# A conditional residual chain on one core: LoRA scaled on A instead of B, a reordered step loop, and an unsplit last product

**Profiler page.** The page is one execution under the profiler, slowest core; times in us unless marked ns, Lnnn a source line. Parts: engine busy times, 40 slices in busy tenths (PEclk is TensorE's granted clock), DMA queues, the critical chain, the costliest instruction groups (busy, mean ns, idle before and its releaser), DMA issues.

```text
span 70.9 us, 1096 instructions
## 1 busy us (share of the span) xinstructions
PE 64.7 (91%) x297; PEld 51.1 (72%) x297; DVE 47.6 (67%) x95; ACT 38.3 (54%) x75; POOL 25.0 (35%) x27
## 2 busy tenths in 40 slices
PE   5929999999999999999999999999999999995940
PEld 5829789878578888886777778777788788862730
DVE  0153533255599979789799797768858577958740
ACT  0715052387798796696566866443565534664200
POOL 4000298007655757696554493000700000000040
PEclk9999999999999999999999999999999999999999
DMA  0599999999997000000000000000000000000115
GB/s 0 110 325 331 286 295 307 271 305 212 307 325 245 23 0 0 5 0 0 0 5 0 0 0 0 0 0 9 0 0 0 0 0 0 0 0 0 54 46 195
DMA packets 8708, 6.48 MB, mean 91 GB/s; under 512 B 1408, under 2 KB 7168, under 8 KB 8704
## 3 DMA queue, kind: packets, MB, share of 16 engines
q1 hardware_dynamic: 8128, 6.23, 29.3%
q10 hardware_dynamic: 576, 0.21, 1.1%
HBM read 5.91 MB, written 0.52 MB: 91 GB/s over the span
## 4 chain that ended last, share of the span: by engine, by line
PE 65%; DVE 12%; ACT 8%; DMA 5%; issue 3%; POOL 2%; DVEq 0%; ACTq 0%; POOLq 0%
PE acc_ps L648 7%; PE up_ps L627 6%; PE up_ps L630 6%; PE gate_ps L627 6%; PE gate_ps L630 6%; PE acc_ps L640 6%; PE up_ps L624 6%; PE acc_ps L641 5%; PE gate_ps L624 5%; ACT h_hi L363 5%; DMA b_nat<-in_L_cond_Bs 5%; DVE up_ps L478 4%; DVE h_lo L494 3%; DVE up_ps L476 2%; POOL w_lo L277 2%
## 5 line engine op out<-in xcount | busy, mean ns | idle before, releaser
L277 POOL TENSOR_TENSOR w_lo<-w_raw,w_hi 128x512 fp32r<-128x512 f32 x15 | 19.4, 1293 | 19.4 <-ACT w_hi L337 12.6
L363 ACT ACTIVATE h_hi<-up_ps 128x512 fp32r<-128x512 f32 x23 | 13.8, 599 | 17.8 <-DVE up_ps L478 11.0
L494 DVE TENSOR_TENSOR h_lo<-up_ps,h_hi 128x512 fp32r<-128x512 f32 x23 | 15.9, 691 | 9.7 <-ACT h_hi L363 9.6
L372 ACT ACTIVATE gelu_g<-gate_ps 128x512 f32<-128x512 f32 x24 | 14.2, 593 | 1.6 <-PE gate_ps L627 1.6
L478 DVE SCALAR_TENSOR_TENSOR up_ps<-up_ps,route_w,gelu_g 128x512 f32<-128x512 f32 x15 | 11.3, 750 | 0.0
L640 PE MATMUL acc_ps<-h_hi,w_hi 128*128 128x512 f32 x24 | 10.0, 415 | 0.8 <-ACT h_hi L360 0.8
L648 PE MATMUL acc_ps<-h_lo,w_hi 128*128 128x512 f32 x24 | 10.3, 429 | 0.1
L627 PE MATMUL up_ps<-x_hi,w_lo 128*128 128x512 f32 x24 | 9.3, 395 | 0.2 <-POOL w_lo L277 0.2
L627 PE MATMUL gate_ps<-x_hi,w_lo 128*128 128x512 f32 x24 | 9.4, 392 | 0.0
L630 PE MATMUL gate_ps<-x_lo,w_hi 128*128 128x512 f32 x24 | 9.4, 392 | 0.0
L641 PE MATMUL acc_ps<-h_hi,w_lo 128*128 128x512 f32 x24 | 9.4, 392 | 0.0
(11 more groups left out here) (93 smaller groups left out, 77.3 us busy)
## 6 DMA issues: line engine op xcount, KB each, us to landing
w_raw<-in_L_cond_skill_gate SPq DMA_DIRECT2D x4, 256.0 KB, 3.4
w_raw<-in_L_cond_skill_up SPq DMA_DIRECT2D x4, 256.0 KB, 3.7
w_raw<-in_L_cond_skill_down SPq DMA_DIRECT2D x4, 256.0 KB, 4.2
gw<-in_L_cond_weight SPq DMA_DIRECT2D x2, 512.0 KB, 6.6
x_nat<-in_x SPq DMA_DIRECT2D x2, 256.0 KB, 4.1
out<-out_sb SPq DMA_DIRECT2D x3, 128.0 KB, 1.7
w_raw<-in_L_cond_shared_gate SPq DMA_DIRECT2D x1, 256.0 KB, 3.2
w_raw<-in_L_cond_shared_up SPq DMA_DIRECT2D x1, 256.0 KB, 4.2
```

What stands on the lines that cost most here:

```text
L277: nc.gpsimd.tensor_tensor(w_lo[:, ws, m], w_raw[:, ws, m], w_hi[:, ws, m].bitcast(F32), ALU.subtract).then_inc(w_lo_ready, 1)
L363: nc.scalar.activation(h_hi[:, s % H_SLOTS], up_ps[s % UPS][:], ACT.Copy).then_inc(h_hi_ready, 1)
L372: nc.scalar.activation(gelu_g[:, s % GELUS], gate_ps[s % GATES][:], ACT.Gelu_apprx_tanh) \
L494: nc.vector.tensor_tensor(h_lo[:, s % H_SLOTS], up_ps[s % UPS][:], h_hi[:, s % H_SLOTS].bitcast(F32), ALU.subtract).then_inc(h_lo_ready, 1)
```

**Timings so far.**

| what | before |
|---|---|
| median of 3 runs | 72.03 us |
| the profiled execution: its time, its span | 72.73 us, 70.9 us |
| TensorE matmul busy | 64.7 us (91%) |
| VectorE busy | 47.6 us (67%) |
| ScalarE busy | 38.3 us (54%) |
| GpSimd busy | 25.0 us (35%) |
| VectorE h_lo (L494), 23 of them, mean | 691 ns, 9.6 us of waits for ScalarE h_hi |
| ScalarE h_hi (L363), 23 of them, mean | 599 ns, 16.7 us of waits for VectorE's product |
| VectorE product (L478), 15 of them, mean | 750 ns |
| weight sum (L460), 14 of them, mean | 480 ns |

**Task.**

```python
def _L0_cond_ref(x, w, W_base, b_base, As, Bs):      # As (8,16,128), Bs (8,128,16)
    out = einsum('btc,oc->bto', x, W_base) + b_base
    h = einsum('btc,erc->bter', x, As)
    return out + einsum('bter,eor,be->bto', h, Bs, w) * (32.0 / 16)
def _gemma_mlp(x, gate_w, up_w, down_w):             # 128 -> 512 -> 128
    return (gelu(x @ gate_w, approximate=True) * (x @ up_w)) @ down_w
# L1: shared mlp, plus the top 2 of 8 skill mlps of each row, weighted by their softmax shares
# L2, L3: x @ ((sum over g of y[b,g] * weight[g]) * mask).T + bias
x = x + L0(x); x = x + L1(x); x = x + L2(x); x = x + L3(x)
```

**Change tried.** Layer 0: `cond` was multiplied into B (two copies, each transposed, then copied out of PSUM); now it is multiplied into A as a scale per partition (`lora_scale`, made by a few small VectorE operations from the identity), and B is transposed once. Row 1's layer 0 weight comes ahead of row 0's product, and filler matmuls (`keep_busy`) are 31 at the start and two pairs later, in place of 24 and one group of four. `a_sb` is loaded on the other queue. Both halves of xT are copied by ScalarE. The first gate products are cut into halves for x1_lo too. In the step loop ScalarE does gelu of step s ahead of h_hi of s-1, and VectorE the product of s ahead of h_lo of s-1; the weight sums come two steps later. The last step's h isn't split: its down product is one fp32 product in two column halves. `output(0, 1)` moves ahead of the last two down products.

```diff
-        SUMS_AT = {s: 2 if s in (7, 9, 11, 13) else 1 for s in range(4, 16)}
-        MASK_AT, X2_AT, FOLD_AT, W23_AT, OUT0_AT = 16, 18, 19, 21, 23
+        SUMS_AT = {s: 2 if s in (10, 12, 14, 16) else 1 for s in range(6, 18)}
+        MASK_AT, X2_AT, FOLD_AT, W23_AT, OUT0_AT = 18, 19, 20, 22, 23
-        BUSY_AT_START = 24 * P
+        BUSY_AT_START = 31 * P
 # GpSimd, ahead of its weight splits
+            pool.wait_ge(lora_a_in, 16)
+            pool.wait_ge(select_step, 4)
+            nc.gpsimd.tensor_tensor(a_w[:, 1], a_sb[:], lora_scale[:, 1:2].to_broadcast([P, D]), ALU.mult) \
+                .then_inc(a_w1_ready, 1)
 # ScalarE
+            nc.scalar.activation(a_w[:, 0], a_sb[:], ACT.Copy, scale=lora_scale[:, 0:1]).then_inc(a_w0_ready, 1)
-            for s in range(STEPS + 1):
+            for s in range(STEPS):
+                act.wait_ge(gate_ready, s + 1)
+                if s >= GELUS:
+                    act.wait_ge(h_ready, s - GELUS + 1)
+                nc.scalar.activation(gelu_g[:, s % GELUS], gate_ps[s % GATES][:], ACT.Gelu_apprx_tanh) \
+                    .then_inc(gelu_done, 1)
                 if s >= 1:
                     h_upper(s - 1)
-                if s < STEPS:
...
 # VectorE, head
+            nc.vector.reduce_sum(own_group[:], ident[:].rearrange("p (a g o) -> p a g o", a=1, o=R), AX_X) \
+                .then_inc(select_step, 1)
+            nc.vector.tensor_tensor(cond_own[:], cond_row[:], own_group[:].to_broadcast([P, B, E]), ALU.mult) \
+                .then_inc(select_step, 1)
-            for b in range(B):
-                nc.vector.tensor_tensor(b_w[:, b], b_nat[:].rearrange("q e (l r) -> q l e r", l=BL),
...
+            nc.vector.reduce_sum(cond_col[:], cond_own[:], AX_X).then_inc(select_step, 1)
+            nc.vector.tensor_scalar(lora_scale[:], cond_col[:], LORA_SCALING, None, ALU.mult).then_inc(select_step, 1)
+            dve.wait_ge(lora_b_in, 16)
+            nc.vector.tensor_copy(b_lr[:], b_nat[:].rearrange("q e (l r) -> q l e r", l=BL)).then_inc(b_lr_ready, 1)
 # VectorE, steps
-            for s in range(STEPS + 1):
+            for s in range(STEPS):
+                h_product(s)
+                if s >= 1:
+                    h_lower(s - 1)
                 if s in SUMS_AT:
                     group_sums(sum(n for t, n in SUMS_AT.items() if t < s), SUMS_AT[s])
-                if s >= 1:
-                    h_lower(s - 1)
-                if s < STEPS:
-                    h_product(s)
 # TensorE, head
             layer0_lora(0)
-            keep_busy(4 * P)
-            layer0_row0()
             layer0_base(1)
             layer0_lora(1)
+            keep_busy(2 * P)
+            layer0_row0()
+            keep_busy(2 * P)
 # TensorE, end
+            def down_last():
+                b, k = UNITS[LAST // NC]
+                ws, c = weight_set(b, k), LAST % NC
+                pe.wait_ge(w_in[ws][2], 16)
+                for half, ts in enumerate(HALVES):
+                    pe.wait_ge(h_ready, LAST + half + 1)
+                    last = mm(acc_ps[b][:, ts], w_raw[:, ws, 2, c * P:(c + 1) * P], h_last[:, ts], start=False,
+                              stop=half == len(HALVES) - 1)
+                last.then_inc(down_done, 1)
+                if s == OUT0_AT + 1:
+                    pe.wait_ge(bias23_ready, 1)
+                    output(0, 1)
+                if s - LAG == LAST:
+                    down_last()
+                else:
+                    down(s - LAG)
-            pe.wait_ge(bias23_ready, 1)
-            output(0, 1)
```

More of the change, by code:

```diff
@@ L83, in cond_resid_kernel @@
         wbase_sb = sb("wbase_sb", [P, D])
-        b_w = sb("b_w", [Q, B, BL, E, R])
-        bT_w = sb("bT_w", [P, B, P])
+        b_lr = sb("b_lr", [Q, BL, E, R])
+        bT = sb("bT", [P, P])
+        a_w = sb("a_w", [P, B, D])
+        own_group = sb("own_group", [P, 1, E])
+        cond_own = sb("cond_own", [P, B, E])
+        cond_col = sb("cond_col", [P, B])
+        lora_scale = sb("lora_scale", [P, B])
         w0_eff = sb("w0_eff", [P, B, P])
@@ L132, in cond_resid_kernel @@
         busy_ps = acc_ps[1]
-        bT_ps = [misc_ps, up_ps[1]]
+        bT_ps = misc_ps
         xT_ps = [[gate_ps[0], gate_ps[1]], [acc_ps[1], acc_ps[1]]]
@@ L157, in cond_resid_kernel @@
         xT_ps_ready = sem("xT_ps_ready")
-        xT_by_dve = sem("xT_by_dve")
-        xT_by_act = sem("xT_by_act")
-        b_w_ready = sem("b_w_ready")
+        xT_ready = sem("xT_ready")
+        b_lr_ready = sem("b_lr_ready")
         bT_ps_ready = sem("bT_ps_ready")
-        bT_w_ready = sem("bT_w_ready")
+        bT_ready = sem("bT_ready")
+        select_step = sem("select_step")
+        a_w0_ready = sem("a_w0_ready")
+        a_w1_ready = sem("a_w1_ready")
         w0_ps_ready = sem("w0_ps_ready")
@@ L227, in _ @@
             sp.dma_start(x_nat[:, 0], x_v[0]).then_inc(x_in[0], 16)
-            sp.dma_start(a_sb[:], lora_a.rearrange("e r c -> (e r) c")).then_inc(lora_a_in, 16)
             sp.dma_start(w_raw[:, 0, 0], shared_gate).then_inc(w_in[0][0], 16)
@@ L317, in _ @@
                           cond.rearrange("b e -> (b e)").partition_broadcast(P)).then_inc(condrow_in, 16)
+            act.dma_start(a_sb[:], lora_a.rearrange("e r c -> (e r) c")).then_inc(lora_a_in, 16)
             act.dma_start(wbase_sb[:], w_base).then_inc(wbase_in, 16)
@@ L322, in _ @@
             nc.scalar.activation(tiny[:, 1:2], tiny[:, 0:1], ACT.Gelu_apprx_tanh)
[L324 to L333, removed]
+            act.wait_ge(lora_a_in, 16)
+            act.wait_ge(select_step, 4)
+            nc.scalar.activation(a_w[:, 0], a_sb[:], ACT.Copy, scale=lora_scale[:, 0:1]).then_inc(a_w0_ready, 1)
+            for half in range(2):
+                ts = slice(half * T // 2, (half + 1) * T // 2)
+                act.wait_ge(xT_ps_ready, half + 1)
+                nc.scalar.activation(xT[:, ts], xT_ps[0][half][:, ts], ACT.Copy).then_inc(xT_ready, 1)
             def w_split(s, m):
@@ L345, in x1_upper @@
                                          bias=bias0[:, 0:1]).then_inc(x1_hi_ready, 1)
-            weight_lora(1)
-            act.wait_ge(xT_ps_ready, 2)
-            nc.scalar.activation(xT[:, T // 2:], xT_ps[0][1][:, T // 2:], ACT.Copy).then_inc(xT_by_act, 1)
             x1_upper(0)
+            act.wait_ge(topk_step, B + 1)
+            nc.scalar.activation(top_tanh[:], top_dif[:], ACT.Tanh, scale=0.5).then_inc(top_tanh_ready, 1)
             act.wait_ge(w_hi_ready, 2)
@@ L399, in _ @@
         def _(dve):
+            dve.wait_ge(ident_ready, 2)
+            nc.vector.reduce_sum(own_group[:], ident[:].rearrange("p (a g o) -> p a g o", a=1, o=R), AX_X) \
+                .then_inc(select_step, 1)
             dve.wait_ge(condrow_in, 16)
+            dve.wait_ge(select_step, 1)
+            nc.vector.tensor_tensor(cond_own[:], cond_row[:], own_group[:].to_broadcast([P, B, E]), ALU.mult) \
+                .then_inc(select_step, 1)
             for b in range(B):
                 nc.vector.max(top_val[:, b], cond_row[:, b]).then_inc(topk_step, 1)
-            dve.wait_ge(lora_b_in, 16)
-            for b in range(B):
-                nc.vector.tensor_tensor(b_w[:, b], b_nat[:].rearrange("q e (l r) -> q l e r", l=BL),
-                                        cond_row[0:Q, b].rearrange("q (a e c) -> q a e c", a=1, c=1)
-                                        .to_broadcast([Q, BL, E, R]), ALU.mult).then_inc(b_w_ready, 1)
+            dve.wait_ge(select_step, 2)
+            nc.vector.reduce_sum(cond_col[:], cond_own[:], AX_X).then_inc(select_step, 1)
             dve.wait_ge(topk_step, B)
@@ L411, in _ @@
                 .then_inc(topk_step, 1)
+            dve.wait_ge(select_step, 3)
+            nc.vector.tensor_scalar(lora_scale[:], cond_col[:], LORA_SCALING, None, ALU.mult).then_inc(select_step, 1)
+            dve.wait_ge(lora_b_in, 16)
+            nc.vector.tensor_copy(b_lr[:], b_nat[:].rearrange("q e (l r) -> q l e r", l=BL)).then_inc(b_lr_ready, 1)
             for b in range(B):
                 nc.vector.max_index(top_idx[:, b], top_val[:, b], cond_row[:, b]).then_inc(topk_step, 1)
+            dve.wait_ge(bT_ps_ready, 1)
+            nc.vector.tensor_copy(bT[:].rearrange("p (q l) -> p l q", l=BL),
+                                  bT_ps[:, 0:P].rearrange("p (l q) -> p l q", l=BL)).then_inc(bT_ready, 1)
             def layer0_weight(b):
@@ L417, in layer0_weight, with w_upper, x1_lower @@
                 nc.vector.tensor_tensor(w0_eff[:, b], w0_ps[b][:, 0:P], ident[:], ALU.add).then_inc(w0_ready, 1)
-            dve.wait_ge(xT_ps_ready, 1)
-            nc.vector.tensor_copy(xT[:, 0:T // 2], xT_ps[0][0][:, 0:T // 2]).then_inc(xT_by_dve, 1)
             layer0_weight(0)
-            for m in range(2):
+            def w_upper(m):
                 dve.wait_ge(w_in[0][m], 16)
                 nc.vector.tensor_copy(w_hi[:, 0, m], w_raw[:, 0, m]).then_inc(w_hi_ready, 1)
-            def x1_lower(b):
```

(57 more changed lines are left out.)

**Predicted.** TensorE was taken to bound the kernel from about 13 to 62 us. Savings of 1.1 (loop), 0.4 (early waits), 1.0 (tail) and 0.3 (head) sum to 2.8 us off 72.03: 69.2 us, range 68.0 to 70.4.

**Effect.** Change in run time: -5.8%.

| what | before | after |
|---|---|---|
| median | 71.88 us (71.61 to 72.15, 5 runs) | 67.71 us (67.59 to 69.23, 5 runs) |
| ratio | | 0.9415, 95% interval 0.9376 to 0.9454 |
| the profiled execution: time, span | 72.73 us, 70.9 us | 69.23 us, 67.2 us |
| TensorE matmul busy | 64.7 us (91%) | 62.5 us (93%) |

The kernel is 4.2 us faster, 67.7 us where 69.2 was forecast with 68.0 as the lower end. The profiled execution of the changed kernel is the longest of its five; the other four lie between 67.59 and 68.00 us with spans of 65.5 to 65.9 us, and the experiments on the fillers show what sets them apart.

The account below looks back on a forecast made before the run.

Parts of the forecast that it names:

- The step that failed: Head: two of four B transposes go, 0.27 us; fillers stay the same in number between landings.
- The step loop: Steps of gate, up and down passes: breaking the VectorE/ScalarE loop saves 1.1 of the 1.2 us TensorE waits for h_lo.
- the early waits: Early steps: gelu ahead of h_hi brings expert splits forward, removing most waits for w_lo and h_hi, 0.4 us.
- The tail: Last up product to x2T: only TensorE's queue remains, 3.6 us where it was 4.6, saving 1.0 us.
- the 0.2 us of the forecast: Tail: the fp32 last product takes 0.2 us longer than three split passes.
- The way to end slower: Small VectorE operations before B copy, later h_lo with two weight sums delay TensorE; fp32 product adds: 72.9 us; slower 0.04.

**Why the prediction was wrong.**

The change made the kernel 4.2 us faster (71.88 to 67.71 us, ratio 0.9415) where 2.8 us and a time of 69.2 us were forecast, outside the range of 68.0 to 70.4.

**The main causes.** The new order in the step loop is the largest: with the old order put back alone the kernel took 70.58 us, 2.9 us more. The second is that TensorE's clock mostly rises earlier in the head. In the profiled execution of the kernel before it ran at 1.2 GHz until about 11.5 us (passes of 128 columns every 0.107 us), then at 2.4 GHz. With nothing changed in the kernel before but 38 filler matmuls at the start in place of 24, its four transposes of x took 0.66 us in place of 1.12 and the kernel went from 71.99 to 70.76 us (ratio 0.9839, interval 0.9813 to 0.9865): 1.2 us for the earlier rise. The changed kernel with 38 fillers took 67.96 us. Between these two, whose clocks are both up by 5.0 us, the change is worth 2.8 us, the forecast sum; that it is met so closely is in part luck, as the steps gave 0.3 us more than forecast and the head 0.1 less. The other 1.4 us of the 4.2 are the clock, which the sum left out: the fillers took 1.1 to 1.2 us off the kernel before, and with 38 of them the changed kernel was 0.25 us slower than with 31, for a reason that no run shows.

**The step that failed** is the head's. It said that the fillers stay the same in number between landings and gave the head 0.27 us, for the two B transposes that go. That holds for the four later fillers, but at the start the diff has 31 in place of 24, which run until 4.2 us in place of 3.5, and the transposes start 0.1 us earlier; together TensorE stood still there for 0.60 us in place of 1.45. What that does to the clock was put at nothing, without a reason, and it is worth some 1.2 us. The Trainium skill, "TensorE: Matmul & The Clock Gate" (What's actually happening), says that the default state is throttled and activity releases the throttle, and that where the release falls varies from run to run; the traces agree, with rises at 3.5 to 5.0 us in four of them and at 8.2 to 11.5 us in the other four, in kernels whose heads differ by little, each time while TensorE was at work. From the transposes of x on at the same clock, the head's gain is 0.18 us, near to the forecast 0.3.

**Fillers or head?** Neither alone moved the rise for certain. 31 fillers in the old head gave 70.43 us once and 72.0 to 72.2 three times; 24 in the new head gave 67.42, 68.08, 68.97 and 69.17. Both together gave 67.6 to 68.0 in four of five runs. How much each adds to the odds of an early rise stays open. 38 fillers suffice in either head, by the times of six of six runs each. Why they do stays open too: in all four traces with an early rise the clock rose before the last filler had ended, at 3.5 to 5.0 us, so the standstill behind the fillers came after it; in the other four it was still at the lower level when the fillers, 24 or 31, had ended.

**The step loop** was explained rightly and sized a little low. The forecast had VectorE and ScalarE waiting for one another (product, h_hi, h_lo, next product) and TensorE waiting for them, and took 1.1 us for the loop and 0.4 us for the early waits. With 38 fillers in both, the stretch from the third step's gate product to the last up product went from 48.10 to 46.34 us, 1.76 for 1.5: the nine slow steps gave 1.21 for 1.1, and one early step went from 2.51 to 2.04 us, 0.47 for 0.4. Steps of 2.04 us, as forecast, run wherever nothing else is put between them, and VectorE's waits for h_hi fell from 9.6 to 0.1 us. Taken away alone from the new kernel the order costs more, 2.70 us in the same stretch. The loop itself costs what it did; the surplus of 1.0 us lies in one step near the end, where TensorE waits 0.71 us for the folding of layers 2 and 3 (`wres`, which GpSimd makes from the `wmask` that VectorE, behind, makes late).

**The tail** was right in size: 3.6 us forecast from the last up product to x2T, 3.58 measured, 1.0 us saved. Its queue on TensorE was also the right reason: the 0.8 us that TensorE waited there for the last h_hi are gone. The fp32 product isn't what saves: with h split again and all else new, the split's low part is ready before its pass and x2T comes 3.40 us behind, 0.18 sooner, as the 0.2 us of the forecast had it. With the old order put back and the fp32 product kept the tail is 3.57 us too, but there TensorE had waited for VectorE a few steps before, at the folding, and VectorE's last product started 1.02 us behind TensorE's last up product in place of 2.12. From the third step to x2T that kernel takes 52.61 us, the kernel before with 38 fillers 52.69, the changed one with 38 fillers 49.93. So the order carries nearly all of the gain of steps and tail; whether the fp32 product would shorten the old tail no run shows. Moving `output(0, 1)` ahead puts its 0.45 us into the queue before x2T, where the kernel before ran it while TensorE waited for x2T anyway (64.40 us, with 38 fillers); back there it might save up to 0.45 us, an estimate from these rows that no run tests.

**The way to end slower**, VectorE's small operations ahead of the B copy and the doubled weight sums, didn't come about: the copy of B starts at 4.42 us, 0.04 behind the multiplication it replaces, and the steps keep 2.04 us.

**What to carry to other kernels.**

Read the pitch of the passes in the head, not only the clock row: where 128 columns take 0.107 us, ask whether the change alters what TensorE does before them, and give that its own term and its own spread. Before crediting a change with such a gain, give both kernels so many fillers that the clock rises early in every run (38 here) and compare those. Where two parts of a change aim at the same wait, undo each alone, and look where the wait went: here the loop's order already made room for the split, the unsplit fp32 product then cost 0.18 us, and with the old order back the wait moved from the tail into a step before it.

**What the runs showed of the hardware.**

- Fillers of 128 columns started every 0.107 us before the rise of the clock and every 0.06 us after it (the kernel before with 38 fillers, around 3.5 us). The page showed a granted clock of 1.00 on both sides, as the trace has no clock record before the rise.
- In eight traces the clock rose at 3.5, 3.8, 4.2 and 5.0 us, before the last filler had ended, or at 8.2, 9.1, 9.6 and 11.5 us, among the products of the head; none rose in between.
- The early rise returned 1.2 us in the head of the changed kernel: with 38 fillers its third step began at 11.73 us in place of 12.95, for a clock that rose 4.1 us sooner. Part of the rest went into waits: the transposes of x waited 0.19 us for x to land, the first up product 0.16 us for VectorE's cast of the up weights.
- A product of 512 columns in fp32 took 0.88 us in the chain of the changed kernel (L658), three fp32r passes 0.68.
